# Chunk schedule of a recommendation kernel: half 3 ends and x0 of tile 2 is turned in chunk 16 instead of 17, 55 instead of 53 half rows run between the chunks

### Which function is being tuned?

```python
t = item_id_feat + item_img_feat
seq_emb = item_table[item_seq]                      # 512 x 50 rows of 128
x = concat([t, seq_emb, t - seq_emb, t * seq_emb])
scores = relu(x @ aw1 + ab1) @ aw2 + ab2            # masked where item_seq == 0
hist_feat = einsum('bs,bsd->bd', softmax(scores), seq_emb)
sparse = stack([like, view, item_id, item_img, hist])
w = sigmoid(relu(mean(sparse) @ se_w1 + se_b1) @ se_w2 + se_b2)
se = sparse * w
bil = pairwise products (se[:, i] @ bil_W[i]) * se[:, j]   # 10 of them
xc = dnn_in = concat([se, bil])                     # 512 x 1920
for i in range(2):
    xc = dnn_in * (xc @ cross_K[i] + cross_bias[i]) + xc
h = gelu(ln(xc @ w1 + b1)); h = gelu(ln(h @ w2 + b2))
return sigmoid(h @ w3 + b3)
```

### Which lines change?

The counts of units per chunk are other from chunk 15 on, and three formulas become tables. By chunk, units ahead of the scores / behind the next turn:

| chunk | 14 | 15 | 16 | 17 | 18 | 19 |
|---|---|---|---|---|---|---|
| before | 3/1 | 2/2 | 2/1 | 3/2 | 3/1 | 3/0 |
| after | 3/1 | 3/3 | 4/2 | 2/2 | 2/2 | 1/0 |

Half 3 (the second half of tile 1, units 33 to 43) so ends in chunk 16, where it ended in 17, and with it go `half_done(3)` and the turn of x0 of tile 2. Mix 3 moves from chunk 16 to 15, round 5 from 16 to 17. Units 53 and 54 move ahead of the scores of chunk 19.

```diff
-    BETWEEN = (0, 2, 2, 1, 2, 2, 2, 3, 2, 2, 3, 2, 2, 3, 3, 3)
-    BEHIND = (1, 1, 1, 1, 1, 1, 2, 1, 2, 1, 1, 2, 1, 2, 1, 0)
+    BETWEEN = (0, 2, 2, 1, 2, 2, 2, 3, 2, 2, 3, 3, 4, 2, 2, 1)
+    BEHIND = (1, 1, 1, 1, 1, 1, 2, 1, 2, 1, 1, 3, 2, 2, 2, 0)
+    HALVES = {FIRST + 3: 0, FIRST + 6: 1, FIRST + 9: 2, FIRST + 11: 3}
+    MIXES = {FIRST + 2: 0, FIRST + 5: 1, FIRST + 8: 2, FIRST + 10: 3, FIRST + 14: 4}
+    ROUNDS = {FIRST + 4: 0, FIRST + 5: 1, FIRST + 7: 2, FIRST + 8: 3, FIRST + 10: 4, FIRST + 12: 5,
+              FIRST + 13: 6, FIRST + 14: 7}
     def round_at(n):
-        at = n - FIRST - 4
-        return 2 * (at // 3) + at % 3 if at >= 0 and at % 3 < 2 else None
+        return ROUNDS.get(n)
     def half_at(n):
-        at = n - FIRST - 3
-        i = at // 3 if at >= 0 and at % 3 == 0 else None
+        i = HALVES.get(n)
     def mix_at(n):
-        at = n - FIRST - 2
-        return at // 3 if at >= 0 and at % 3 == 0 else None
+        return MIXES.get(n)
```

### Where does the old version spend its time?

One profiled execution on the slowest core, in us unless ns is written; L12 is line 12 of the kernel. 1 busy time (PEld: TensorE's weight loads), 2 busy tenths in 40 slices (PEclk: granted clock), 3 DMA queues, 4 the chain that ended last, 5 costly groups with the idle time before them and its releaser, 6 DMA issues.

```text
span 557.0 us, 6698 instructions
## 1 busy us (share of the span) xinstructions
PE 527.2 (95%) x2440; PEld 362.9 (65%) x2440; DVE 328.7 (59%) x640; ACT 208.2 (37%) x374; POOL 204.1 (37%) x219
## 2 busy tenths in 40 slices
PE   7699999898999999799999899999999999999997
PEld 7455644564565545456555677788888888888885
DVE  2435677358788886675596998536446345352235
ACT  2344542335445454264414765313122132131314
POOL 6777777777777777777000000000000000000011
PEclk8988999999999999899999999999999999999999
DMA  5973668965676866677657986642332432312000
GB/s 128 290 263 126 196 217 281 389 212 182 204 227 218 276 188 211 212 235 227 213 159 289 355 281 178 167 114 72 107 105 71 133 80 76 110 58 113 2 0 0
DMA packets 61887, 97.00 MB, mean 174 GB/s; under 512 B 9479, under 2 KB 40262, under 8 KB 61855
## 3 DMA queue, kind: packets, MB, share of 16 engines
q1 hardware_dynamic: 55327, 83.20, 45.4%
q0 software_dynamic: 6528, 13.38, 9.0%
HBM read 88.69 MB, written 7.87 MB: 173 GB/s over the span
## 4 chain that ended last, share of the span: by engine, by line
PE 49%; POOL 31%; issue 11%; DVE 6%; DMA 1%; ACT 1%; POOLq 0%; SPq 0%; DVEq 0%; ACTq 0%
POOL seq L671 30%; PE pA L1725 9%; PE pA L1727 9%; PE pA L1726 9%; PE pA L1616 4%; PE pH L1616 2%; PE pT L1767 2%; PE pT L1769 2%; PE pT L1768 2%; DVE k_split L1001 2%; PE pH L1468 1%; DMA seq<-in_L_rec_item_table,idx 1%; PE pT L1448 1%; POOL fv L663 1%; PE pM L1590 1%
## 5 line engine op out<-in xcount | busy, mean ns | idle before, releaser
L671 POOL DMA_INDIRECT seq<-in_L_rec_item_table,idx x200 | 195.0, 975 | 61.0 <-issue 61.0
L681 POOL TENSOR_TENSOR spread<-spread,minus_half 128x1 f32<-128x1 f32 x8 | 4.4, 550 | 282.7 <-DVE spread L1373 282.7
L1616 PE MATMUL pA<-k_slot,x0T 128*128 128x512 f32 x220 | 96.0, 575 | 0.0
L1725 PE MATMUL pA<-x,w_hi 128*128 128x512 f32 x225 | 88.0, 391 | 0.0
L1727 PE MATMUL pA<-x,w_lo 128*128 128x512 f32 x225 | 87.6, 389 | 0.0
L1726 PE MATMUL pA<-x,w_hi 128*128 128x512 f32 x225 | 87.6, 389 | 0.0
L823 ACT CAST w_hi<-w_raw 128x1920 fp32r<-128x1920 f32 (+1 forms) x19 | 32.8, 1724 | 126.3 <-PE pA L1727 106.9
L1616 PEld LDWEIGHTS pA<-k_slot,x0T 128*128 128x128 f32 x220 | 39.8, 191 | 36.3 <-issue 33.9
L1222 DVE SCALAR_TENSOR_TENSOR xf<-pA,vec,x0T 128x512 f32<-128x512 f32 x15 | 11.2, 749 | 76.1 <-PE pA L1727 76.1
L704 ACT COPY s_t<-pT 128x1280 f32<-128x1280 f32 x20 | 24.5, 1225 | 70.1 <-PE pT L1448 70.0
L1001 DVE TENSOR_TENSOR w_lo<-w_raw,w_hi 128x1920 fp32r<-128x1920 f32 (+1 forms) x19 | 38.9, 2046 | 19.9 <-ACT w_hi L823 19.9
(11 more groups left out here) (236 smaller groups left out, 781.9 us busy)
## 6 DMA issues: line engine op xcount, KB each, us to landing
k_slot<-in_L_rec_cross_K SPq DMA_DIRECT2D x48, 512.0 KB, 5.0
k_slot<-in_L_rec_cross_K SPq DMA_DIRECT2D x48, 448.0 KB, 4.4
w_raw<-in_L_rec_cross_K SPq DMA_DIRECT2D x14, 960.0 KB, 5.6
early_rows<-k_slot SPq DMA_DIRECT2D x8, 512.0 KB, 3.0
w_raw<-in_L_rec_w SPq DMA_DIRECT2D x5, 768.0 KB, 4.6
early_rows<-k_slot SPq DMA_DIRECT2D x8, 448.0 KB, 2.7
seq<-in_L_rec_item_table,idx POOLq DMA_INDIRECT x200
mix_rows<-early_rows SPq DMA_DIRECT2D x6, 512.0 KB, 6.0
```

What stands on the lines that cost most here:

```text
L671: nc.gpsimd.indirect_dma_start(seq[n % RING][:, q, :], None, items, bass.IndirectOffsetOnAxis(ap=idx[:, t, s0 + q:s0 + q + 1], axis=0))\
L1616: ins = mm(accs[j], x0T[:, t, k, :], slots[slot_of(u)][:, j * BANK:j * BANK + acc_width(2 * h + j)], start=False, stop=(k == KT - 1))
L1725: mm(acc, hi, x1[:, :, 0, k, :], start=(k == 0), stop=False)
```

### How long did it take before?

| | |
|---|---|
| median of 3 runs | 559.99 us (558.09 to 560.61) |
| the profiled execution's own time | 558.88 us |
| its span in the profile | 557.0 us |
| granted TensorE clock, mean | 0.986 |
| TensorE matmul busy | 527.2 us, 95% |
| VectorE busy | 328.7 us, 59% |
| ScalarE busy | 208.2 us, 37% |
| GpSimd busy | 204.1 us, 37% |
| chain of waits, by engine | TensorE 49%, GpSimd 31%, issue 11%, VectorE 6% |

### What happened to the run time?

The edit cost 0.74% of the run time.

The changed kernel takes 563.62 us (median of 15 runs, 560.73 to 566.24), the kernel before 560.2 us (median of 15 runs, 556.21 to 561.82). The ratio is 1.0074, 95% interval 1.0055 to 1.0092: slower by 0.7%, some 4 us. The profiled execution took 563.11 us.

A forecast was written before the change was run, and what follows sets the result against it. Gathers set the pace up to chunk 16, then a full TensorE; its later turn of x0 of tile 3 (3.4 to 4.5 us), perhaps 1 us of half speed, was summed as 560.0 + 4 = 564.0 us, range 560.8 to 567.0 us.

The forecast's parts named there:

- The pause ahead of chunk 16 can be filled: TensorE idles 4.05 us until chunk 16's rows land; one more unit moved ahead of 231 us gains 1.5 us.
- up to 1.1 us of clock: At chunk 16, a shorter pause may spare slow transposes on TensorE (2.40 against 1.29 us), 1.1 us more at best.
- VectorE starts chunk 19 too late and TensorE waits some 6 us for x0 of tile 3: Four more units delay chunk 19's hidden layer; TensorE arrives at about 292 us, VectorE is ready at 297.6 to 298.7 us.
- The turn of x0 of tile 3 starts 3.4 to 4.5 us later: TensorE's turn after chunk 19 starts that much later, as the hidden layer's end moves by 4.5 to 5.6 us.
- Half speed after the pause may add 1 us: TensorE may run at half speed behind its wait for x0 of tile 3, adding 1 us.
- Nothing behind it gives the delay back: Behind the turn of x0 of tile 3 both engines go on in step, so the 3.4 to 4.5 us stay lost.

The follow-up runs named there:

- the first part alone: Kernel before with half 3 and the turn of x0 of tile 2 in chunk 16, still 50 units ahead of chunk 19's hidden layer: 556.51 us against 559.71 us, ratio 0.9951.
- the second part alone: Kernel before with 54 units ahead of chunk 19's hidden layer, one behind it, half 3 still ending in chunk 17: 567.7 us against 559.71 us, ratio 1.0151.

### Why was the prediction right, and which sizes in it were off?

**The pause ahead of chunk 16 can be filled: right.** It was said that only work ahead of 231 us can gain, one unit of 1.5 us and up to 1.1 us of clock. With that part alone (half 3 in chunk 16, but the old number of units at chunk 19) the kernel took 556.51 us against 559.71 us, ratio 0.9951: 2.7 us of gain where 2.6 us were summed. In its trace the ten transposes of chunk 16 took 1.29 us and the whole pause of 4.05 us was gone, more than one unit fills; the rest of it was taken up by lateness: the turn of chunk 5 began at 105.8 us in that trace and at 101.6 us before.

**VectorE starts chunk 19 too late and TensorE waits some 6 us for x0 of tile 3: right, and it is the main cause.** The wait is 5.8 us. The turn of x0 of tile 3 needs chunk 19 ended on VectorE, which takes 16.9 us from the end of that chunk's hidden layer in both kernels. The cover, TensorE's own work from there to the turn, fell from 17.9 to 11.2 us: two units fewer between hidden layer and scores, two fewer behind the scores. It was also said that VectorE reached the softmax 7.0 us behind the hidden layer, as long as three units lasted. Those units took 5.3 us, and with one unit in their place VectorE still needed 7.0 us (278.76 to 285.75 us), as it had its own list of work to end first; so the path did not shrink with them, which the forecast assumed without saying why. With only the four more units ahead of chunk 19's hidden layer (54, half 3 still in chunk 17) the kernel took 567.7 us against 559.71 us, ratio 1.0151, and showed the same wait of 5.75 us. With two units put back behind the hidden layer the wait was 2.3 us and the time that of before, 559.04 against 559.71 us. So the whole change is a gain of 2.7 us and a larger loss: 7 us by the ratio of the whole change against that of the first part alone (1.0074 against 0.9951), 8.5 us by the second part alone, apart by no more than the intervals of these ratios allow. The Trainium skill, on its page "PSUM — Partial Sum Buffer", section "Engine vs sequencer instructions", says that matmuls start and complete in program order; the trace agrees, since units 60 and 61, which need nothing of tile 3, stood behind the waiting turn for its 5.8 us.

**The turn of x0 of tile 3 starts 3.4 to 4.5 us later: 1.5 us in one trace of the changed kernel, 3.6 us in another; the typical size is open.** In the first trace the hidden layer of chunk 19 ended 2.5 us later than before, not 4.5 to 5.6 us. The forecast filled 1.5 us of the pause of 4.05 us; in that execution all of it was filled, because TensorE came to that point later, by work that is the same in both kernels: the turn of chunk 5 began at 104.5 us in the trace of the kernel after and at 101.6 us before. Lateness that the pause takes up does not count. In a second profiled execution of the same changed kernel TensorE began the turn of chunk 16 another 2.0 us later (232.52 against 230.49 us), the hidden layer of chunk 19 ended at 280.80 us, 4.5 us later than before, TensorE reached the turn at 292.03 us and began it at 297.78 us, all as forecast. So this term depends on how early or late an execution reaches chunk 16, and single profiles cannot size it.

**"Half speed after the pause may add 1 us": too small, 2.6 us.** This is the term that was mis-sized. It was taken from the pause of 4.05 us, behind which ten transposes lost 1.1 us (2.40 against 1.29 us). Behind the wait of 5.8 us the turn took 3.5 instead of 1.75 us and the next two units 3.9 instead of 3.0 us, and the stretch from the turn to the end lasted 265.6 us against 262.8 us. The two kernels without a long wait there had 262.8 us (half 3 in chunk 16 alone) and 263.4 us (two units put back), the one with the second part alone 265.8 us. With 23 matmuls filling the wait the transposes were back at 1.53 us and the stretch at 263.2 us, but the median, 562.99 us, was only 0.8 us below the unfilled kernel's 563.77 us in the same series, with intervals of 0.3% to either side. So that the stretch runs slowly behind the long wait is shown; how much of it a typical execution would get back is open. The Trainium skill, page "TensorE: Matmul & The Clock Gate", section "HAM oscillation — how this bites in real kernels", tells of the same pattern in a kernel whose matmuls start slow behind each wait for a DMA; the trace agrees for this wait, with a granted clock of 0.50 from 296 to 300 us against 1.00 in the same stretch before.

The sum of 4 us met the 4.1 us that the ratio gives in part by luck. A delay of 3.4 to 4.5 us with 2.6 us behind it would have made 6 to 7 us, and the second trace does show 7.0 us (span 564.0 against 557.0 us), but in an execution that was slower than the median of its kernel (566.02 against 563.77 us). By the ratio, 4.1 less 2.6 us leaves about 1.5 us for the delay of a typical execution; this is an estimate. If it holds, the delay was taken too high by about as much as the slow stretch was taken too low.

**Nothing behind it gives the delay back: right.** TensorE's waits for split matrix rows are 3.4 us in the kernel after and 3.3 us before.

### What carries over to other kernels?

Ahead of an in-order wait, measure from the event that starts the other engine's chain, not from the end of the phase: compare the other engine's path from that event (here 16.9 us) with your own work from that event to the wait (17.9 us before, 11.2 us after). Filler moved from behind that event to a place in front of it thins the cover by its own length, while TensorE comes to the wait no later: four units fewer behind the hidden layer took 6.7 us of cover, the slack of 1.0 us was used up, and 5.7 us of wait were left. Filler in a pause in which the chain does not yet run was a gain. If a change has both, try the parts alone: here the first part alone was a gain of 0.5%.

### What did the runs show of the hardware that was not expected?

A pause of TensorE of 2.3 us was followed by full speed in one place (twelve transposes 1.53 us, ahead of the turn of x0) and by half speed in another (ten transposes 2.39 us, at chunk 16 of the kernel with the second part alone):

```profile
229.57 2.39 PE L1448 MATMUL pT<-ident,seq 128*128 128x128 f32 x10 [2.27 <-DMA seq<-in_L_rec_item_table,idx]
```

Nor did the place tell them apart. At the hidden layer of chunk 8, a part in which the programs are the same, a wait of 2.38 us was followed by full speed in the kernel before and by half speed in the one with the second part alone:

```profile
139.28 1.30 PE L1468 MATMUL pH<-p_t,w_p 128*64 128x512 f32 x8 [2.38 <-DVE p_t L1015]
137.64 2.40 PE L1468 MATMUL pH<-p_t,w_p 128*64 128x512 f32 x8 [2.38 <-DVE p_t L1015]
```

So the length of a wait alone does not say whether slow running follows; what decides it these traces do not show. An fp32 matmul of 128 x 128 by 128 columns took 0.227 us, two records of the trace, where a transpose of the same shape took 0.11 us, one record. And over the eight traces, whose programs are the same up to chunk 14, the turn of chunk 5 began between 99.8 and 107.1 us: positions in single profiles differ by more than the effect of this change.
